# Two transformer blocks on one core: new places for the second block's attention steps among the first block's score tiles

**Trace summary.** The page is one execution under the profiler, slowest core; times in us unless marked ns, Lnnn a source line. Parts: engine busy times, 40 slices in busy tenths (PEclk is TensorE's granted clock), DMA queues, the critical chain, the costliest instruction groups (busy, mean ns, idle before and its releaser), DMA issues.

```text
span 2209.3 us, 34388 instructions
## 1 busy us (share of the span) xinstructions
PE 1975.2 (89%) x12991; PEld 981.8 (44%) x12991; DVE 1537.1 (70%) x2667; ACT 1088.2 (49%) x1962; POOL 807.1 (37%) x705
## 2 busy tenths in 40 slices
PE   4787868899988998899988998899988998899989
PEld 3354334544444444544444444544444444544434
DVE  5666567885788767875788767875788767875422
ACT  4475543753456443753456343753456343753230
POOL 2173433741246213741245213741246213741021
PEclk8899889999999999999999999999999999999999
DMA  8442552023321333023321333023321332013212
GB/s 307 146 164 105 191 195 100 26 87 96 129 73 40 105 115 101 26 88 96 132 68 40 107 113 101 26 87 96 131 71 40 109 111 101 26 62 97 91 38 96
DMA packets 152027, 216.97 MB, mean 98 GB/s; under 512 B 74172, under 2 KB 115424, under 8 KB 139704
## 3 DMA queue, kind: packets, MB, share of 16 engines
q1 hardware_dynamic: 144088, 191.66, 26.3%
q10 hardware_dynamic: 7776, 23.10, 2.8%
HBM read 161.97 MB, written 35.72 MB: 89 GB/s over the span
## 4 chain that ended last, share of the span: by engine, by line
PE 55%; DVE 25%; ACT 9%; issue 6%; POOL 3%; DMA 1%; SPq 0%; ACTq 0%; DVEq 0%; POOLq 0%
PE banks L1430 10%; PE banks L1432 10%; PE banks L1431 10%; PE banks L1388 5%; PE banks L1331 4%; DVE memory L1205 4%; PE banks L1278 4%; DVE memory L1202 3%; PE banks L1243 2%; DVE memory L1016 2%; ACT memory L1250 2%; PE banks L1102 2%; PE banks L1193 2%; PE banks L1313 1%; DVE memory L1031 1%
## 5 line engine op out<-in xcount | busy, mean ns | idle before, releaser
L1430 PE MATMUL banks<-memory 128*128 128x512 bf16 x1536 | 586.1, 382 | 25.9 <-DVE memory L1678 5.9
L1431 PE MATMUL banks<-memory 128*128 128x512 bf16 x1536 | 585.5, 381 | 0.0
L1432 PE MATMUL banks<-memory 128*128 128x512 bf16 x1536 | 585.1, 381 | 0.0
L1261 POOL TENSOR_TENSOR memory<-memory 128x512 bf16<-128x512 f32 x332 | 375.4, 1151 | 371.0 <-ACT memory L1250 370.0
L1250 ACT ACTIVATE memory<-banks 128x512 f32<-128x512 f32 x512 | 290.4, 598 | 131.3 <-PE banks L1243 129.1
L1656 POOL TENSOR_TENSOR memory<-memory 128x512 bf16<-128x512 f32 x128 | 153.8, 1204 | 459.1 <-DVE memory L1651 459.1
L1193 PE MATMUL banks<-memory 96*128 96x512 bf16 x512 | 188.6, 395 | 72.8 <-DVE memory L1205 41.4
L1430 PEld LDWEIGHTS banks<-memory 128*128 128x128 bf16 x1536 | 150.7, 98 | 215.3 <-issue 40.0
L1205 DVE TENSOR_REDUCE memory<-banks 128x1 f32<-128x512 f32 x320 | 207.6, 679 | 42.4 <-PE banks L1193 41.9
L1432 PEld LDWEIGHTS banks<-memory 128*128 128x128 bf16 x1536 | 150.8, 98 | 184.0 <-issue 4.4
L1431 PEld LDWEIGHTS banks<-memory 128*128 128x128 bf16 x1536 | 150.9, 98 | 170.5 <-issue 3.5
(11 more groups left out here) (173 smaller groups left out, 2775.4 us busy)
## 6 DMA issues: line engine op xcount, KB each, us to landing
memory<-weight_parts SPq DMA_DIRECT2D x80, 1024.0 KB, 4.8
memory<-head_parts SPq DMA_DIRECT2D x192, 128.0 KB, 2.6
head_parts<-memory SPq DMA_DIRECT2D x64, 256.0 KB, 2.2
memory<-in_x SPq DMA_DIRECT2D x32, 256.0 KB, 3.4
memory<-ada_rows SPq DMA_DIRECT2D x16, 512.0 KB, 4.5
memory<-in_L_cond_w_fc ACTq DMA_DIRECT2D x2, 4096.0 KB, 14.9
memory<-in_L_cond_mlp_w SPq DMA_DIRECT2D x8, 1024.0 KB, 9.2
weight_parts<-memory SPq DMA_DIRECT2D x8, 1024.0 KB, 5.8
```

The costliest lines, as they stand in the source:

```text
L1261: eng.tensor_tensor(prob_lo[:, e % RING], expo[:, e % RING], prob_hi[:, e % RING], ALU.subtract).then_inc(ok.sem, 1)
L1430: pe.matmul(bank, lh, rh, start=(k == 0), stop=False)
L1431: pe.matmul(bank, lh, rl, start=False, stop=False)
L1432: mm = pe.matmul(bank, ll, rh, start=False, stop=(k == KC - 1))
```

**Starting point.**

| | before |
|---|---|
| median of 3 runs | 2208.48 us |
| profiled execution: its time / its span | 2211.1 us / 2209.3 us |
| TensorE matmuls busy | 1975.2 us (89%) |
| VectorE busy | 1537.1 us (70%) |
| ScalarE busy | 1088.2 us (49%) |
| GpSimd busy | 807.1 us (37%) |
| mean granted TensorE clock | 0.973 |
| chain that ended last | PE 55%, DVE 25%, ACT 9%, issue 6%, POOL 3% |

**Task.**

```python
# block 0, x: (8, 512, 512)
xn = adaln(x, c, g1, w_ada1, b_ada1)
qkv = bitlinear(xn, w_qkv, b_qkv).reshape(B, T, 3, H, hd)      # H = 16, hd = 32
q, k, v = (qkv[:, :, i].transpose(0, 2, 1, 3) for i in range(3))
attn = softmax(einsum('bhqd,bhkd->bhqk', q, k) * hd ** -0.5)
o = einsum('bhqk,bhkd->bhqd', attn, v).transpose(0, 2, 1, 3).reshape(B, T, D)
x = x + bitlinear(o, w_proj, b_proj)
xn = adaln(x, c, g2, w_ada2, b_ada2)
x = x + bitlinear(gelu(bitlinear(xn, w_fc1, b_fc1)), w_fc2, b_fc2)
# block 1
h = film(rmsnorm(x, norm1_w), cond, film1_w, film1_b)
Q, K, V = h @ q_w + q_b, h @ k_w + k_b, h @ v_w + v_b
attn = softmax(einsum('bnd,bmd->bnm', Q, K) * D ** -0.5)
x = x + (einsum('bnm,bmd->bnd', attn, V) @ proj_w + proj_b)
h = film(rmsnorm(x, norm2_w), cond, film2_w, film2_b)
x = x + gelu(h @ mlp_w1 + mlp_b1) @ mlp_w2 + mlp_b2
```

**Change tried.** It does five things. The second block's score products (tiles 2 and 3) and its projection products can be placed quarter by quarter, one quarter being three matmuls; the four quarters of each tile are all given the same slot. The tables of VectorE and ScalarE for these steps are now independent of TensorE's. The late q and k parts of block 0, the squares, norms, transposes and FiLM steps of block 1, and the eight MLP quarters get other slots. The cuts that mix block 1's MLP steps with block 0's MLP change by one or two jobs. And of the 64 rest tiles of a sample VectorE now has 20 where it had 24 (12, 14, 17, 23, 34, 38, 39, 42-45, 47, 51-53, 55, 58, 59, 61, 63), GpSimd 44 where it had 40.

```diff
-LATE_QK = {(0, 6): ("q", 2), (0, 12): ("k", 2), (1, 3): ("q", 3), (1, 6): ("k", 3)}
-LATE_SCALE = {(0, 5): ("q", 2), (0, 9): ("k", 2), (1, 3): ("q", 3), (1, 7): ("k", 3)}
-LATE_HIGH = {(0, 5): ('q', 2), (0, 9): ('k', 2), (1, 4): ('q', 3), (1, 9): ('k', 3)}
-LATE_LOW = {(0, 6): ('q', 2), (0, 12): ('k', 2), (1, 5): ('q', 3), (1, 8): ('k', 3)}
+LATE_QK = {(0, 4): ('q', 2), (0, 12): ('k', 2), (1, 2): ('q', 3), (1, 8): ('k', 3)}
+LATE_SCALE = {(0, 4): ('q', 2), (0, 9): ('k', 2), (1, 2): ('q', 3), (1, 7): ('k', 3)}
+LATE_HIGH = {(0, 4): ('q', 2), (0, 9): ('k', 2), (1, 4): ('q', 3), (1, 10): ('k', 3)}
+LATE_LOW = {(0, 5): ('q', 2), (0, 12): ('k', 2), (1, 4): ('q', 3), (1, 10): ('k', 3)}
-M_AT = ((3, 8), (3, 11), (3, 14), (4, 1), (4, 4), (4, 7), (4, 10), (4, 13))
+M_AT = ((3, 11), (3, 13), (3, 15), (4, 2), (4, 3), (4, 5), (4, 9), (4, 15))
-ACT_CUTS = (1, 6, 8, 9)
-DVE_CUTS = (2, 3, 4, 6, 8, 9, 10, 11, 12)
-BOUNDS = (14, 14, 15, 16, 17, 18, 19, 20, 21, 22, 23, 24, 25, 26, 27, 27)
+ACT_CUTS = (1, 6, 7, 10)
+DVE_CUTS = (2, 3, 3, 6, 7, 9, 10, 11, 12)
+BOUNDS = (14, 14, 15, 17, 17, 18, 19, 20, 20, 21, 23, 23, 24, 26, 27, 27)
-TURN_AT = ((2, 7), (2, 9), (2, 11), (2, 13))
-NORM_AT = ((1, 14), (1, 15), (2, 0), (2, 1))
-SQUARE_AT = ((1, 4), (1, 6), (1, 8), (1, 10))
-PT_AT, PT_READ = (((0, 3), (0, 10), (0, 15)), ((0, 2), (0, 11), (0, 14)))
-S_AT = ((0, 4), (0, 7))
-PROJ_AT, PROJ_READ = (((0, 16), (0, 21), (1, 0), (1, 5)), ((0, 15), (0, 22), (0, 23), (1, 5)))
+TURN_AT, FILM_FULL, FILM_HIGH, FILM_LOW = (((2, 5), (2, 7), (2, 9), (2, 12)), ((2, 5), (2, 7), (2, 9), (2, 12)), ((2, 6), (2, 8), (2, 10), (2, 13)), ((2, 7), (2, 9), (2, 11), (2, 14)))
+NORM_AT = ((1, 14), (1, 15), (2, 0), (2, 2))
+SQUARE_AT = ((1, 0), (1, 1), (1, 5), (1, 11))
+PT_AT, PT_HIGH, PT_LOW = (((0, 3), (0, 10), (0, 16)), ((0, 2), (0, 11), (0, 15)), ((0, 2), (0, 11), (0, 15)))
+S_AT, S_MAX, S_EXP = (((0, 4), (0, 4), (0, 4), (0, 4), (0, 8), (0, 8), (0, 8), (0, 8)), ((0, 4), (0, 8)), ((0, 4), (0, 8)))
+PROJ_AT, PROJ_READ = (((0, 16), (0, 16), (0, 16), (0, 16), (0, 20), (0, 20), (0, 20), (0, 20), (1, 0), (1, 0), (1, 0), (1, 0), (1, 5), (1, 5), (1, 5), (1, 5)), ((0, 17), (0, 20), (0, 23), (1, 5)))
-MAX_AT = {(0, 17): 0, (1, 8): 1, (2, 11): 2, (3, 10): 3}
-HIGH_AT = {(0, 17): 0, (1, 9): 1, (2, 10): 2, (3, 9): 3}
-LOW_AT = {(0, 17): 0, (1, 11): 1, (2, 11): 2, (3, 12): 3}
-EXTRA_DVE = (17, 22, 25, 30, 34, 38)
-EXTRA_POOL = (48, 52, 56, 60)
+MAX_AT = {(0, 18): 0, (1, 9): 1, (2, 9): 2, (3, 9): 3}
+HIGH_AT = {(0, 18): 0, (1, 11): 1, (2, 10): 2, (3, 9): 3}
+LOW_AT = {(0, 18): 0, (1, 13): 1, (2, 11): 2, (3, 10): 3}
+EXTRA_DVE = (12, 14, 17, 23, 34, 38, 39)
+EXTRA_POOL = (46, 48, 49, 50, 54, 56, 57, 60, 62)
...
-        def s1(pe, i, t):
+        def s1(pe, i, t, ks=range(KC)):
...
-            b = take(pe, plan1, ("s", t), i)
+            b = take(pe, plan1, ("s", t), i) if ks[0] == 0 else plan1["s", t][0]
...
-                        lambda k: (act_h[:, 0, k], act_h[:, 1, k]), full[b])
+                        lambda k: (act_h[:, 0, k], act_h[:, 1, k]), full[b], ks)
...
-        def proj1(pe, i, t):
-            all_done(pe, plan1, [("v", TT - 1), ("pT", t)], i, ("proj", t))
-            b = take(pe, plan1, ("proj", t), i)
+        def proj1(pe, i, t, ks=range(KC)):
+            if ks[0] == 0:
+                all_done(pe, plan1, [("v", TT - 1), ("pT", t)], i, ("proj", t))
+            b = take(pe, plan1, ("proj", t), i) if ks[0] == 0 else plan1["proj", t][0]
...
+        quarters = lambda name, first, places: [(at, (name, first + k // KC, (k % KC,))) for k, at in enumerate(places)]
+        PE_AT = place(*quarters("s", 2, S_AT), *((at, ("pT", t + 1)) for t, at in enumerate(PT_AT)),
+                      *quarters("proj", 0, PROJ_AT),
...
+        DVE_AT = place(*s_p(S_MAX, PT_LOW), *((at, ("proj", t)) for t, at in enumerate(PROJ_READ)),
+                       *((at, ("low", k)) for k, at in enumerate(FILM_LOW)))
+        ACT_AT = place(*s_p(S_EXP, PT_HIGH), *((at, ("square", t)) for t, at in enumerate(SQUARE_AT)),
...
+                       *((at, ("full", k)) for k, at in enumerate(FILM_FULL)),
+                       *((at, ("film", k)) for k, at in enumerate(FILM_HIGH)))
```

More of the change, by code:

```diff
@@ L1613, in p_low @@
                               act_k[:, 0, :, t * P:(t + 1) * P], ALU.subtract).then_inc(free[b].sem, 1)
-        def proj1(pe, i, t):
-            all_done(pe, plan1, [("v", TT - 1), ("pT", t)], i, ("proj", t))
-            b = take(pe, plan1, ("proj", t), i)
+        def proj1(pe, i, t, ks=range(KC)):
+            if ks[0] == 0:
+                all_done(pe, plan1, [("v", TT - 1), ("pT", t)], i, ("proj", t))
+            b = take(pe, plan1, ("proj", t), i) if ks[0] == 0 else plan1["proj", t][0]
             cols = slice(t * P, (t + 1) * P)
             three_terms(pe, banks[:, b], lambda k: (act_k[:, 0, k, cols], act_k[:, 1, k, cols]),
-                        lambda k: (act_v[:, 0, k], act_v[:, 1, k]), full[b])
+                        lambda k: (act_v[:, 0, k], act_v[:, 1, k]), full[b], ks)
         def proj_add1(dve, i, t):
@@ L1698, in two_blocks @@
             (at, ("pT", t + 1)) for t, at in enumerate(p_at)]
-        PE_AT = place(*s_p(S_AT, PT_AT), *((at, ("proj", t)) for t, at in enumerate(PROJ_AT)),
+        quarters = lambda name, first, places: [(at, (name, first + k // KC, (k % KC,))) for k, at in enumerate(places)]
+        PE_AT = place(*quarters("s", 2, S_AT), *((at, ("pT", t + 1)) for t, at in enumerate(PT_AT)),
+                      *quarters("proj", 0, PROJ_AT),
                       *((at, ("turn", k)) for k, at in enumerate(TURN_AT)), *((at, (*M[k // KC], (k % KC,))) for k, at in enumerate(M_AT)))
-        DVE_AT = place(*s_p(S_AT, PT_READ), *((at, ("proj", t)) for t, at in enumerate(PROJ_READ)),
-                       *((later(at, 2), ("low", k)) for k, at in enumerate(TURN_AT)))
-        ACT_AT = place(*s_p(S_AT, PT_READ), *((at, ("square", t)) for t, at in enumerate(SQUARE_AT)),
+        DVE_AT = place(*s_p(S_MAX, PT_LOW), *((at, ("proj", t)) for t, at in enumerate(PROJ_READ)),
+                       *((at, ("low", k)) for k, at in enumerate(FILM_LOW)))
+        ACT_AT = place(*s_p(S_EXP, PT_HIGH), *((at, ("square", t)) for t, at in enumerate(SQUARE_AT)),
                        *((at, ("norm", t)) for t, at in enumerate(NORM_AT)),
-                       *((at, ("full", k)) for k, at in enumerate(TURN_AT)),
-                       *((later(at, 1), ("film", k)) for k, at in enumerate(TURN_AT)))
+                       *((at, ("full", k)) for k, at in enumerate(FILM_FULL)),
+                       *((at, ("film", k)) for k, at in enumerate(FILM_HIGH)))
         @block.sync
```

**Predicted.** No engine was taken as full; TensorE waits mostly for VectorE's row maxima. Per stage 1.1 us from rest tiles plus 0.4 from new places, seven stages of 1.5: 2208.5 - 10.5 = 2198 us, between 2180 and 2215.

**After the run.** Run time went down by 1.6%.

The changed kernel takes 2172.92 us (median of 4 runs, 2168.14 to 2178.92) against 2208.59 us (median of 4): ratio 0.9837, 95% interval 0.9807 to 0.9867, so 36 us or 1.6% faster. The profiled execution has a span of 2169.9 us.

The account below looks back on a forecast made before the run.

Parts of the forecast that it names:

- The bound lies between TensorE and VectorE; TensorE's waits are for maxima.: Attention slots, seven two-sample stages: no engine full; TensorE's waits mostly for row maxima to free a bank, 70.3 us.
- The steps' new places bring 0.4 us a stage.: Seven two-sample stages: moved steps give fewer waits for maxima and, with a clock that was 0.95 there, save 0.4 us each.
- The lists: Four rest tiles a stage leave VectorE for GpSimd: 3.3 us off VectorE, 4.6 us onto GpSimd, 1.1 us counted on path.
- The strongest way to slower: GpSimd's late rests hold up the products with values, 2 us a stage.: Tiles 46, 48, 49, 50 give GpSimd 4.6 us in five slots; value products wait, 2222 us; slower by over 0.3%: 0.19.
- Quarters in one slot change nothing.: Attention slots: placing products in quarters removes and adds no work, because the four quarters keep one slot.
- The clock: In the 64 slots with exponentials, a clock that was 0.95 is part of the 0.4 us a stage from new places.

**Why the direction was right and the size was not.**

The forecast was 2198 us, 10 us less; measured were 2172.92 us, 36 us less (ratio 0.9837, 0.9807 to 0.9867).

**The main cause.** The attention slots of the seven stages with both samples became 5.5 us shorter each, 38 us in all, with nearly the same work: 28.9 to 26.3 us in the 24 slots with scores by query alone, 64.9 to 62.0 in the 64 with exponentials. What went is waiting. VectorE (row maxima) and TensorE (scores) feed each other through a few banks, ScalarE's exponentials feed VectorE's rest tiles, and VectorE's idle time fell from 4.7 to 2.3 us in the 24 slots and from 9.3 to 6.0 in the 64. In the 24 slots nearly all of that were two waits, 1.66 us for TensorE and 0.79 for ScalarE; in the 64, VectorE's waits for score tiles fell from 3.0 to 0.8 us and those for exponentials from 4.2 to 3.0. The clearest case is 12 projection matmuls that stood between the two score tiles of one pair, whose maxima VectorE takes in one instruction, so that it idled 1.66 us; moving these alone by one slot, in the kernel before, took 8 us off by the medians and 10 by the ratio (0.9953, 0.9936 to 0.9971). With block 1's first steps, the late q and k parts and the turned maxima (the steps that transpose the row maxima for the scores by key) in their new places, and everything else as before, the kernel took 2183.0 us: 27 of the 36 us.

**"The bound lies between TensorE and VectorE; TensorE's waits are for maxima."** Right. The forecast named these 70.3 us, about 9 a stage, and then took almost nothing of them.

**"The steps' new places bring 0.4 us a stage."** This is the step that failed. It was a guess with no row behind it, 2.8 us in all, and new places alone, with the lists untouched, brought 27 us, about 3.9 a stage. The timeline of VectorE before had the gaps, 1.66 us with TensorE as the releaser and 0.79 us with ScalarE, which together are nearly all of the 2.6 us won in the 24 slots. They could have been read off and matched against the moved entries. The forecast gave three quarters of its gain to the lists instead, so that it had the direction right is in part luck.

**"The lists" (which rest tiles VectorE computes and which GpSimd) "take 3.3 us a stage from VectorE, a third of it on the path."** The mechanism fell. VectorE's rest tiles took 141.4 us before and 136.2 after for 28 fewer, since one takes 918 ns instead of 818: 0.7 us a stage, not 3.3. In the kernel before the new lists alone made it slower (2220.5 us, ratio 1.0063); in the changed kernel undoing them cost 24 us, and undoing only the late list (tiles from 42 on) nothing (2173.9 us). So in the changed kernel it is the order of VectorE's early rests (12, 14, 23, 39 instead of 22, 25, 30) that counts. The early list was not tried alone at the old places, and by what chain of waits it works was not isolated.

**"The strongest way to slower: GpSimd's late rests hold up the products with values, 2 us a stage."** The wait came: 1.1 to 14.4 us in all, one of 1.8 us in each stage. But TensorE had already stood 1.5 us a stage at this place, for something that the profile does not show, and that fell to 0.3. On the path the late rests cost 0.7 us a stage (62.0 against 61.3 us without them), 5 us, hidden under a gain seven times as large.

**"Quarters in one slot change nothing."** Not tested alone. Where one tile's quarters were really put in four slots the kernel took 2174.0 us, the same.

**The clock** has a small share: the mean granted clock rose from 0.972 to 0.975. Over 50 runs of the kernel before, the time falls by about 0.95 us for each 0.001 of the mean clock (least squares), which by this estimate makes it 2 to 3 us of the 36. The forecast counted on it in the 64 slots, and there the clock dropped in five of the seven profiled stages before and in one after; but in the 24 slots it dropped in one before and in three after. Against seven undisturbed stages the slots took 8.2 us more before and 8.5 after, so in the profiled seven stages the clock won next to nothing.

**What stays open**: undone one at a time, the groups cost 24 us (the lists), 23 (the turned maxima), 25 (block 1's first steps), 13 (the FiLM steps) and 6 (the MLP quarters), by their ratios to the kernel before; that sums to far more than 36, and 3 to 7 us of each go with a lower mean clock. They are not shares, and they hang on each other: with the lists alone as before the changed kernel took 2197.3 us, but with the lists, squares, norms, FiLM steps, MLP quarters and cuts all as before only 2183.0. This suggests that the old lists do harm beside the new FiLM and MLP places (the cuts alone changed nothing), but the pairs were not tested.

**What to carry to other kernels.**

Where two engines feed each other through few banks, the busy shares say little: list every gap of each engine in one stage with its releaser, and ask of each moved step whether it stands between the two halves of something the other engine takes at once. Price a change of order from these gaps; and do not judge its parts one by one, since a part that gave nothing alone (the turned maxima, ratio 1.0006) took off 18 us when it was added to block 1's first steps and the late parts (2201.2 to 2183.0 us). Where a run of the tuned kernel gains nothing from a wait that is demonstrably gone, compare the granted clock in the same windows.

**What the runs showed of the hardware.**

**The clock can take a saved wait back.** With the late rests back on VectorE, and the old cuts, the 64 slots of each stage were 0.7 us shorter than in the changed kernel. But in the profiled execution the clock fell in the 24 slots of all seven stages, 27.9 us instead of 26.3, against three of seven in the changed kernel; the mean clock over four runs was 0.972 against 0.975, and the time 2172.75 us, the same. Two stages of the changed kernel show the moment, over the same work, first a stage in which the clock fell, then one in which it did not. Behind the window and its length stand the busy us of TensorE, its weight loads, VectorE, ScalarE and GpSimd, then the granted clock:

```profile
1582.00:1587.00 5.00, 3.09 (x16) 1.42 (x15) 4.72 (x8) 1.99 (x4) 0.00 (x0) 0.99 0.00 1
1587.00:1592.00 5.00, 5.00 (x19) 2.46 (x18) 3.77 (x5) 0.60 (x1) 0.00 (x0) 0.67 0.39 132
```
```profile
1340.60:1345.60 5.00, 3.09 (x17) 1.41 (x16) 4.72 (x8) 1.98 (x4) 0.00 (x0) 1.00 0.02 7
1345.60:1350.60 5.00, 5.00 (x29) 2.63 (x28) 4.91 (x7) 1.18 (x2) 0.00 (x0) 1.00 0.45 150
```

TensorE was busy 3.09 of 5 us ahead in both, and its longest idle time there was 1.14 us in both; then the clock went to its lower level, 1.2 of 2.4 GHz, for part of the next 5 us in the one and stayed up in the other, and the stretch took 1.6 us more. So the fall is not a function of the instructions alone; what decides between the two is not shown here. The Trainium skill (TensorE: Matmul & The Clock Gate, "HAM oscillation — how this bites in real kernels") tells of a clock that falls after idle stretches of TensorE again and again. The trace agrees in part: the clock falls right behind a slack stretch, but in one stage and not in the other over the same idle times, of 1.14 us at most.

**A rest tile on VectorE has no fixed price.** It takes 669 ns at least; the median was 679 ns before and is 750 in the changed kernel, the longest 1464 and 1530. Before, and after:

```profile
L1261 DVE TENSOR_TENSOR memory<-memory x180: 669/679/1464, 172.1 to 1935.9; 128x512 bf16<-128x512 f32 x180
```
```profile
L1261 DVE TENSOR_TENSOR memory<-memory x152: 669/750/1530, 174.1 to 1900.7; 128x512 bf16<-128x512 f32 x152
```

Laid beside GpSimd's instructions in the two traces, the tiles that overlap them for less than 5% of their time took 677 and 680 ns on average and 693 at most; the others took 925 ns before and 969 after. Of the first kind there were 78 of 180 before and 27 of 152 after. So the mean rose from 818 to 918 ns mostly because far fewer tiles ran undisturbed, and moving work to GpSimd freed far less than the mean price promised.

The Trainium skill (SBUF — State Buffer, "SBUF: two separate sides") says that a VectorE operation with two SBUF inputs and a GpSimd operation exclude each other on a shared port pair. The trace agrees in that no tile took over 693 ns unless a GpSimd instruction ran beside it; that the port is the cause was not tested.
